# A transformer layer: the last four heads in two rounds of 256 queries, first stacks built on chip, more work on GpSimd, a new order

## The edit

- The eighth round becomes two, over queries 768 to 1023 and then 512 to 767. Projection, norm and feed-forward of the second half are issued in two blocks of 256 tokens, the later tokens first, in the new order's places beside and after the last round.
- The stacks of the first half's head groups 0 and 1 are made by TensorE: products with a 0/1 matrix ("chooser") place the rows, and ScalarE and VectorE copy them from PSUM. The other stacks still go through memory, in two transfers each and not four; a stack has no regions of zeros any more, and all score products use 64 partitions.
- The mask is added by two products on 64 partitions for each head, not one on 128.
- The maxima of weights and inputs are spread by products on TensorE, not by GpSimd's reduction across partitions; x_rows and wproj are loaded after the stacks of groups 2 and 3.
- GpSimd takes the splits of the second half's queries and keys, the splits of the row maxima, the divisions of rounds 0, 1, 2, 4, 5 and 7 out of 0 to 8, and three hidden products.
- For the last block the residual is added by products on TensorE, and the statistics read PSUM.
- The tables of the order are new, and warm-up products go from 9 to 19.

```diff
-ALL_ROWS = range(5)
-SCALE_ON_DVE = {("l1", 0, 0), ("l1", 1, 0), ("l1", 1, 1), ("l2", 0, 0), ("l2", 1, 0), ("l2", 1, 1)}
-WARM_UP = 9
+SCALE_ON_DVE = {('l1', 1, 1), ('l2', 0, 0), ('l2', 1, 0), ('l2', 1, 1)}
+PARTS_ON_POOL = {(1, 0), (1, 1)}
+DIVIDE_ON_POOL = {0, 1, 2, 4, 5, 7, 9, 10}
+KEPT_BY_ACT = {(0, 0), (1, 1)}
+RESIDUAL_ON_PE = {('dn', 1), ('pj', 0)}
+HIDDEN_ON_POOL = {1, 5, 8}
+WARM_UP = 19
 PV_LAG = 2
+PAIRED = {0, 3, 4}
 NARROW = 2
...
+HEAD_ROUNDS = [(g, 0, 4) for g in range(4)] + [(g, 4, 4) for g in range(3)] + [(3, 6, 2), (3, 4, 2)]
+LATE = [(start - 4) // 2 for _, start, _ in HEAD_ROUNDS[-2:]]
...
-    slots = [[(kt, min(TILES, (half + 1) * TILES - kt), kt >= half * TILES) for kt in range((half + 1) * TILES)]
-             for half in range(NCH)]
-    flat = [(n, s) for n in range(ROUNDS) for s in range(len(slots[n // NG]))]
+    slots = [[(kt, start + count - max(kt, start), kt >= start) for kt in range(start + count)]
+             for _, start, count in HEAD_ROUNDS]
...
+    def units_of(tiles):
+        if tiles == (3, 2, 1, 0):
+            return [(p, qt, 0) for qt in (3, 2) for p in range(2)] + [(None, 1, 0), (None, 0, 0)]
+        if tiles == (7, 6):
+            return [(p, qt, half) for half in range(2) for qt in (7, 6) for p in range(2)]
...
-        stack = [sb(f"stack{g}", [P, NCH, 3, 2, CH], F16) for g in range(NG)]
+        all_parts = sb("all_parts", [P, 2 * NCH, 4, CH], F16)
+        parts = [[all_parts[:, 2 * c + m] for m in range(2)] for c in range(NCH)]
+        stack = [sb(f"stack{g}", [P, NCH, 2, 2, CH], F16) for g in range(NG)]
...
-            sp.wait_ge(consts_ready, 5)
-            for c in range(NCH):
-                for m in range(2):
-                    sp.dma_start(qk_dram[c, m, :, len(PAIRS)], spare_rows[:]).then_inc(spare_stored, 16)
-            sp.dma_start(x_rows[:], x_rows_dram).then_inc(rows_loaded, 16)
-            sp.dma_start(wproj[:], w_proj).then_inc(wproj_loaded, 16)
+            sp.wait_ge(spare_set, 2)
+            for c, m in STORED:
+                sp.dma_start(qk_dram[c, m, :, len(PAIRS)], spare_rows[:]).then_inc(spare_stored, 16)
+            def load_rest():
+                sp.dma_start(x_rows[:], x_rows_dram).then_inc(rows_loaded, 16)
+                sp.dma_start(wproj[:], w_proj).then_inc(wproj_loaded, 16)
...
-                by_pair = qk_dram[c, m].rearrange("(g p i) r d w t -> w g i (r d) p t", g=2, p=2)
+                by_pair = qk_dram[c, m].rearrange("(g p i) r d w t -> w g (i r d) p t", g=2, p=2)
+                for which in (Q, K):
+                    sp.dma_start(stack[g][:, c, which], by_pair[which, g % 2]).then_inc(stack_loaded[g][c], 16)
...
             for step in order:
-                if step[0] == "qk" and step[3] == 1:
+                if step[0] == "pa" and step[3] == 1 and step[1:3] != (0, 0):
                     store_rows(*step[1:3])
                 elif step[0] == "ld":
-                    if step == ("ld", 0, 0):
-                        sp.wait_ge(spare_stored, 16 * NCH * 2)
+                    if step == ("ld", 0, 2):
+                        sp.wait_ge(spare_stored, 16 * len(STORED))
                     load_stack(*step[1:])
+                    if step == ("ld", 0, 3):
+                        load_rest()
...
+            def split_part(c, m, b):
+                k = pool_parts["pa", c, m, b]
+                wait_read(pool, ("qk", c, m), b)
+                pool.tensor_copy(parts[c][m][:, 2 * b, :], part_scaled[k % 2][:]).then_inc(part_split, 1)
+                pool.wait_ge(part_split, 2 * k + 1)
+                pool.tensor_tensor(parts[c][m][:, 2 * b + 1, :], part_scaled[k % 2][:], parts[c][m][:, 2 * b, :],
+                                   ALU.subtract).then_inc(part_split, 1)
...
+            def split_max(n):
+                maxima, halves = maxima_of(n)[:, 0], max_parts_of(n)
+                scaled = scaled_max[n % 2][:, 0:4 * chunk_of(n)[2]].rearrange("k (i p t) -> k i p t", i=2, p=2)
+                if n < NG:
+                    wait_maxima(pool, n)
+                else:
+                    pool.wait_ge(max_step, n - NG + 1)
+                if n >= 2:
+                    pool.wait_ge(max_turned, n - 1)
+                pool.tensor_scalar(scaled, maxima, 1.0 / MAX_UNIT, None, ALU.mult).then_inc(max_scaled, 1)
+                pool.tensor_scalar(halves[:, :, HI], maxima, 1.0 / MAX_UNIT, None, ALU.mult).then_inc(max_scaled, 1)
+                pool.wait_ge(max_scaled, 2 * n + 2)
+                pool.tensor_tensor(halves[:, :, LO], scaled, halves[:, :, HI], ALU.subtract).then_inc(max_parts_ready, 1)
...
+            def divide(n):
+                pool.wait_ge(recips_ready, n + 1)
+                if n and group_of(n) % 2 == 0:
+                    pool.wait_ge(a_ready, n // 2)
+                scale_by_recips(pool, n, divided_by_pool)
...
+            def hidden_on_pool(k, step, width):
+                done = pool_hidden[k]
+                wait_read(pool, step, 1 if step[0] == "gu" else step[3] % 2)
+                if k >= 3:
+                    pool.wait_ge(h_split, k - 2)
+                pool.tensor_tensor(h_sb[k % 3][:, 0:width], up_scaled_sb[done % 2][:, 0:width], gated[k % 2][:, 0:width],
+                                   ALU.mult).then_inc(hidden_done, 1)
+                pool.wait_ge(hidden_done, done + 1)
...
+            def keep_chosen(g, which):
+                step = ("sl", g, which)
+                if which == K:
+                    act.wait_ge(chooser_step, CHOOSER_READY)
+                for p in range(2 if (g, which) in KEPT_BY_ACT else 1):
+                    wait_ready(act, step, p)
+                    if which == Q:
+                        act.copy(stack[g][:, 0, which, p, :], ps[:, pair_bank(step, p), :]).then_inc(free_of(step), 1)
+                    else:
+                        act.activation(stack[g][:, 0, which, p, :], ps[:, pair_bank(step, p), :], ACT.Identity,
+                                       bias=key_shift[:]).then_inc(free_of(step), 1)
...
+            def choose(g, which):
+                step = ("sl", g, which)
+                if (g, which) == (0, Q):
+                    pe.wait_ge(chooser_step, CHOOSER_READY)
+                if g == 0:
+                    wait_read(pe, ("qk", 0, 0), which)
+                wait_free(pe, step)
+                for part in (HI, LO):
+                    for p in range(2):
+                        rows = slice(32 * (2 * g + p), 32 * (2 * g + p + 1))
+                        last = pe.matmul(ps[:, pair_bank(step, p), :],
+                                         chooser[rows, which, part].rearrange("k i r d -> k (i r d)"),
+                                         parts[0][0][rows, 2 * which + part, :], start=part == HI, stop=part == LO)
+                        if part == LO:
+                            last.then_inc(ready_of(step), 1)
...
-                        rows = rows_of(i, n)
+                        rows = rows_of(i)
                         last_of_bank.append(pe.matmul(ps[:, pair_bank(step, i), c0:c0 + w],
-                                                      stack[g][rows, c, i, p, tile_cols(qt % TILES)],
-                                                      stack[g][rows, half, KEYS, p, 0:w], start=True,
+                                                      stack[g][rows, c, Q, p, tile_cols(qt % TILES)],
+                                                      stack[g][rows, half, K, p, 0:w], start=True,
                                                       stop=not on_diagonal(unit)))
-                    for i in range(2) if on_diagonal(unit) else ():
-                        last_of_bank[i] = pe.matmul(ps[:, pair_bank(step, i), c0 + w - P:c0 + w], ident_bf[:], above[:],
-                                                    start=False, stop=True)
+                    for part in range(2) if on_diagonal(unit) else ():
+                        for i in range(2):
+                            last_of_bank[i] = pe.matmul(ps[:, pair_bank(step, i), c0 + w - P:c0 + w],
+                                                        ident_parts[rows_of(i), part, :], above_parts[rows_of(i), part, :],
+                                                        start=False, stop=part == 1)
...
+                    if (c, b) == LAST:
+                        pe.wait_ge(rows_loaded, 16)
+                        for t in (2 * b, 2 * b + 1):
+                            pe.matmul(tile_of(step, t), ident[:], x_rows[:, c * TILES + t, :], start=t % 2 == 0, stop=False,
+                                      skip_group_check=True)
...
+            def gate_and_up(c, b, hc):
+                step = ("gw", c, b, hc)
+                bank = pair_bank(step, hc % 2)
+                if hc % 2 == 0:
+                    wait_free(pe, step)
+                if hc == 0:
+                    pe.wait_ge(ffn_loaded, 16 * 3)
+                for part in (x1_hi[c], x1_lo[c]):
+                    if hc == 0 and part is x1_hi[c]:
```

(138 more changed lines are left out.)

794 lines of the change are left out of this document (506 added, 288 removed).

## The computation

```python
# x: (8, 1024, 256); 16 heads of 16 channels; hidden size 768
q, k, v = split(x @ W_qkv.T)
scores = q @ k.T / sqrt(16), causal mask
attn = softmax(scores)                       # exact, with the row's maximum
x = layernorm(x + (attn @ v) @ W_proj.T)
h = silu(x @ wg.T) * (x @ wu.T)              # weights int / 127
x = layernorm(x + h @ wd.T)
```

## The kernel as it stood

| what | us |
|---|---|
| time, median of 3 runs (238.09 to 238.61) | 238.14 |
| span of the profiled execution, slowest core | 235.7 |
| spans of the 8 cores | 233.7 to 235.7 |
| PE busy | 188.8 (80%) |
| DVE busy | 147.5 (63%) |
| ACT busy | 102.4 (43%) |
| POOL busy | 69.5 (29%) |
| POOL spreads the maxima (L526) | ends at 16.4 |
| last product with the values (L985) | ends at 201.3 |

### One profiled run, no edit

How to read it: one execution, slowest core, us unless ns; L and a number is a source line. 1 busy time by engine, 2 the same in 40 slices (tenths; PEclk the granted TensorE clock), 3 DMA queues, 4 the chain that set the end, 5 groups by cost and what they waited for, 6 DMA issues and landing times.

```text
span 235.7 us, 3328 instructions; the slowest of 8 cores (233.7 to 235.7 us)
## 1 busy us (share of the span) xinstructions
PE 188.8 (80%) x1233; PEld 82.5 (35%) x1233; DVE 147.5 (63%) x228; ACT 102.4 (43%) x208; POOL 69.5 (29%) x88
## 2 busy tenths in 40 slices
PE   6599101780999988969999989999999999597980
PEld 2246000430554633323262334223222432364470
DVE  0635200853387899999979998998962330495454
ACT  2006100020546345444826594657686868213610
POOL 7239910000122213221003420450333513123581
PEclk9889755798599999999999999999999999889996
DMA  5961954665606030000000000000000000001003
GB/s 124 328 254 43 189 107 114 197 162 161 202 15 182 2 90 6 0 0 4 0 0 0 4 1 0 3 1 0 4 0 1 3 0 0 3 0 44 1 0 135
DMA packets 10240, 14.04 MB, mean 60 GB/s; under 512 B 1136, under 2 KB 7536, under 8 KB 10096
## 3 DMA queue, kind: packets, MB, share of 16 engines
q1 hardware_dynamic: 9792, 12.65, 17.7%
q0 software_dynamic: 432, 1.18, 3.0%
HBM read 9.70 MB, written 5.24 MB: 63 GB/s over the span
## 4 chain that ended last, share of the span: by engine, by line
PE 47%; DVE 20%; DMA 14%; issue 7%; SPq 6%; ACT 2%; POOL 1%; POOLq 0%; DVEq 0%
PE ps L985 11%; DMA qk_rows<-parts 9%; PE ps L963 9%; PE ps L1031 9%; DVE row_max L728 8%; PE ps L915 7%; DMA x_t<-in_x_t 3%; SPq L469 3%; PE ps L999 3%; PE ps L1044 3%; PE ps L920 2%; DVE row_max L724 2%; SPq L461 2%; DMA stack<-max_rows 2%; PE ps L888 1%
## 5 line engine op out<-in xcount | busy, mean ns | idle before, releaser
L728 DVE TENSOR_REDUCE row_max<-ps 128x2 f32<-128x1024 f32 (+1 forms) x64 | 71.6, 1153 | 30.6 <-PE ps L920 29.5
L630 ACT ACTIVATE probs<-ps 128x512 f32<-128x512 f32 (+1 forms) x128 | 64.4, 574 | 38.4 <-PE ps L963 37.9
L915 PE MATMUL ps<-stack 64*128 64x512 f16 (+7 forms) x192 | 42.1, 344 | 21.7 <-DMA stack<-qk_rows 17.3
L544 POOL TENSOR_SCALAR_AFFINE_SELECT probs<-probs 128x512 f32<-128x512 f32 x32 | 20.4, 637 | 87.5 <-ACT probs L630 61.4
L963 PE MATMUL ps<-stack 64*128 64x512 f16 (+3 forms) x128 | 36.5, 382 | 7.9 <-DMA stack<-max_rows 6.1
L985 PE MATMUL ps<-probs,v_ones 128*32 128x512 f32 (+3 forms) x384 | 40.8, 498 | 1.8 <-DVE o_turned L760 1.6
L915 PEld LDWEIGHTS ps<-stack 128*128 128x128 f16 (+1 forms) x192 | 12.1, 98 | 48.2 <-DMA stack<-qk_rows 18.3
L963 PEld LDWEIGHTS ps<-stack 64*128 64x128 f16 (+1 forms) x128 | 10.0, 97 | 31.1 <-ACT probs L630 17.0
L626 ACT ACTIVATE probs<-ps 128x512 f32<-128x512 f32 (+1 forms) x32 | 14.0, 488 | 12.8 <-PE ps L956 12.7
L920 PE MATMUL ps<-above,ident_bf 128*128 128x128 bf16 x128 | 18.4, 230 | 0.0
L869 PE MATMUL ps<-x_t,wqkv 128*128 128x512 f32 x32 | 16.1, 656 | 2.4 <-DMA x_t<-in_x_t 2.4
(11 more groups left out here) (84 smaller groups left out, 202.3 us busy)
## 6 DMA issues: line engine op xcount, KB each, us to landing
stack<-qk_rows SPq DMA_DIRECT2D x32, 128.0 KB, 3.0
qk_rows<-parts SPq DMA_DIRECT2D x12, 256.0 KB
x_t<-in_x_t SPq DMA_DIRECT2D x2, 512.0 KB, 7.5
qk_rows<-spare_rows SPq DMA_DIRECT2D x4, 256.0 KB
x_rows<-in_x_rows SPq DMA_DIRECT2D x1, 1024.0 KB, 11.3
out_x<-x_t SPq DMA_DIRECT2D x4, 256.0 KB, 2.5
wqkv<-in_w_qkv SPq DMA_DIRECT2D x1, 512.0 KB, 5.6
wgate<-in_w_gate POOLq DMA_DIRECT2D x1, 384.0 KB, 7.5
```

The costliest lines, as they stand in the source:

```text
L544: pool.affine_select(out=tile, in_=tile, compare_op=ALU.is_ge, fill=0.0, base=0, pattern=[[0, HG], [1, P]], channel_multiplier=-1).then_in ...
L630: act.activation(tile[:, j, 0:w], ps[:, 4 + use % BANKS, 0:w], ACT.Exp, scale=scale_of_exp).then_inc(exp_done, 1)
L728: dve.tensor_reduce(maxima[:, half, :, p, qt % TILES], banks[:, :, 0:w], AX.X, ALU.max).then_inc(free_of(step), 2)
L915: last_of_bank.append(pe.matmul(ps[:, pair_bank(step, i), c0:c0 + w], stack[g][rows, c, i, p, tile_cols(qt % TILES)], stack[g][rows, half, ...
```

## A guess before measuring

TensorE idles at the start; from 60 us the engines bind (VectorE at 90 to 118, TensorE before the tail). 238.1 - 14 - 1.5 - 4 - 2 + 5 + 1, about 222, perhaps 3 to 4 less: 219 us, 210 to 227.

## Measured

Change in run time: -19.0%.

The changed kernel takes 193.5 us against 238.4 us (medians of 4 runs each): a ratio of 0.810, 95% interval 0.805 to 0.815. The profiled execution spans 191.8 us, 43.9 less than the 235.7 of before.

The account below looks back on a forecast made before the run.

Parts of the forecast that it names:

- what the shared array gives back: Score products: dropping the rows filled with zeros lets two products share TensorE's array, perhaps 3 to 4 us more gain.
- new products: Added work: choosing, residual and twice as many mask products, plus narrower operations in the half rounds, 5 us for all.
- the half rounds: The two half rounds: each pays its own transposes, reciprocals and waits, about 1 us added.
- Mask products: Twice as many mask products, on half the rows: they add little if they run side by side; old ones 18.4 us busy.
- the way to the slow side: Mask products do not overlap and GpSimd's slower splits hold up VectorE and the stacks: 20 us added, about 240; slower 0.03.
- The start: First two head groups: without the round trip through memory, about 14 of the 19.4 us wait come back.
- the turned maxima: Wait of 3.8 us for the turned maxima: perhaps 1 to 2 us back, since fewer transfers stand ahead; 1.5 in the sum.
- VectorE's relief: Between 90 and 118 us: moving work to GpSimd brings back about 2 of the 3.9 us that TensorE idles.
- The tail: End of the kernel: narrower last block, its waits filled by the other half's feed-forward, 4 us less of 10.7 us idle.
- the tail's shortening: Work leaving the tail lands where TensorE is already full, so the shortening itself is mostly no gain.

## Review

### Why the prediction was wrong

The forecast was 219 us, 210 to 227; the kernel takes 193.5. The direction was right, and less than half of the gain was foreseen.

**The main cause.** The gain has no single cause; the largest part shown is that two score products now share TensorE's array. Four parts of the change, undone together, cost 30.0 of the 44.8 us (193.5 to 223.5). With the score products of rounds 0 to 4 back in the form that does not share the array, and nothing else changed, the kernel took 11.2 us more (204.7). The three others, each undone alone: stacks built on chip and not through memory, 9.4 us (202.9); the later tokens' block begun beside the last round, 7.0 us (200.6); work moved from VectorE to GpSimd, 5.2 us (198.7). They add up nearly singly. The remaining 14.8 us lie with what those runs left in place: in the kernel with all four undone the first product for the row maxima still starts at 30.1 us, not at 41.2. The queries and keys are ready for their store 3.7 us sooner, and the store is no longer held up: it took 14.2 us beside the loads of three feed-forward weights, which the change also moves away, and 5.6 us without them. That this start is 11 of the 14.8 us, and that those loads were the reason, is read from traces and was not isolated by a run.

**The step that failed: what the shared array gives back.** The prediction added 5 us for new products and 1 for the half rounds to a TensorE that it called full, and took off only 3 to 4 us for dropping the zero rows so that two products can share the array. That term measured 11.2 us. The added products were sized about right: choosing products are busy 1.8 us, those that spread the maxima 2.0, those that add the residual 2.1. Yet TensorE's busy time fell from 188.8 to 172.6 us with 285 more products, so the middle was not a sum that only grows. A pair of 512 columns takes 0.39 us on 64 partitions each and 0.59 us on 128, and rounds 0 to 4 hold 132 pairs of 128 columns for the maxima and as many transposed: at 0.2 us for four of them that is an estimate of 13 us. With the products of those rounds back on 128 partitions TensorE was busy 17 us more, with as many products of the same widths. The numbers for it were in the trace of before: its later rounds already ran on 64 partitions, 60 products of 512 columns in 12.8 us, where 28 on 128 took 8.4, all at full clock from 66 us on: 0.21 us for one against 0.30.

The shared array does not give this everywhere. In the kernel before, with nothing else changed, all score products on 64 partitions made the time 242.2 us for 238.3. A stretch with a full VectorE gave TensorE idle time only, and its granted clock then fell.

The Trainium skill, page "TensorE: Matmul & The Clock Gate", section "Part 3: Packing small matmuls — row/col tiling", says that products which use different row groups of the array run at the same time. The trace agrees: two in 0.39 us, one alone 0.38.

**Mask products.** "If the new ones on half the rows run side by side they add little": right. 256 of them are busy 17.7 us, the 128 of before 18.4. That was also a condition of the way to the slow side, which did not come.

**The start.** Expected 14 us for stacks that need no round trip, and 1.5 for the turned maxima. The first product for the maxima comes 16.9 us earlier, and the 3.8 us wait for the turned maxima is gone whole. So the size was a little low, and the reason was in large part wrong, which is luck: with all stacks through memory again that product still came 10.4 us earlier than before, so the on-chip stacks give 6.5 of the 16.9. The 10.4 are 3.7 us from earlier scales and 8.6 us from the shorter store, less about 2 us for a longer load behind it. The prediction left out what the wait does to the clock: before, TensorE's granted clock averaged 0.60 over the 17 idle us and 0.66 over the next 20 (full is 2.4 GHz, the lower level 1.2 GHz), and the first pairs took 1.04 us instead of 0.59. For the 26 us after the idle stretch that is an estimate of 6 us lost (14.0 busy us at 0.66 and 6.0 at 0.72). Work put in an idle stretch therefore also speeds up what follows it. The Trainium skill, page "TensorE: Matmul & The Clock Gate", section "What's actually happening", says that the clock is low by default and released by activity. The trace agrees: it was low after the idle stretch and full at 24 to 60 us once that stretch had work.

**VectorE's relief.** Expected 2 us from work moved to GpSimd; with most of the moves undone the kernel took 5.2 us more. The step was read from TensorE's idle time in one window (3.9 us in 90 to 118); the better number was VectorE's own work: 6.3 us less of it in a kernel where VectorE is busy 69.7 of 76 us from 24 to 100.

**The tail.** Expected 4 us less idle time; TensorE's idle time in the tail went from 10.7 to 7.2 us, nearly as expected. But beginning the later tokens' block beside the last round is worth 7.0 us: begun after the round, the middle is 2.0 us shorter and the tail 8.9 longer, since TensorE waits 3.7 us and then runs at a lower clock (a gate pair 0.63 us for 0.38). That the tail's shortening is mostly no gain, since TensorE is already full where its work lands, was too strict: taking the block's first work in cost the middle 2.0 us only. The middle, from the first product for the maxima to the last with the values, became 20.3 us shorter (160.1 to 139.8) with it.

**What stays open.** The shared array, VectorE's relief and the tail, each at what it measured less what was expected (11.2 for 3.5, 5.2 for 2, 7.0 for 4), make about 14 of the 25.5 us between forecast and time. The slow products behind the idle start are an estimate of 6 us more. The rest, with the new order and the two half rounds among it, was not isolated.

### What to carry to other kernels

When an engine looks full, ask first what its instructions would cost in another form, and look for both forms in the trace: here rounds 5 to 7 of the old kernel already showed the cheap one. Before blaming one transfer for the lateness of another, look whether it had already landed. Count a wait of TensorE at its length plus the slow products behind it. And try a saving on one engine together with work to fill the room: alone it was worth nothing, in the new order 11 us.

### What the runs showed of the hardware

- Making TensorE's products shorter made a kernel slower: with the score products of all rounds on 64 partitions and nothing else changed, the old kernel took 242.2 us for 238.3 (ratio 1.014, 1.004 to 1.023). On one core TensorE was busy 9.75 of 14 us where it had been 11.62 beside a full VectorE, then the granted clock was 0.67 over the next 14 us where it had been 1.00, and a pair took 0.61 us for 0.39. Not every core showed the drop there: a neighbour stayed at 1.00 (and had 0.87 for 0.99 between 60 and 90 us).
- A store of three transfers of 256 KB landed 14.2 us after its issue where three loads of 384 KB, issued by another engine, ran beside it. Without those loads beside it, a store of that size took 6.5 us later in the same kernel, and 5.6 us in the changed kernel with all stacks through memory. No run moved those loads alone.
- GpSimd took 12.9 us for work that cost VectorE 6.3 us, and the kernel gained 5.2 us by the exchange. In that kernel VectorE and TensorE were busy 69.7 and 69.3 of the 76 us from 24 to 100.
